# The order of the waits ahead of an instruction: data first, buffer second, in a four-layer graph network

### What is the reference?

```python
def _layernorm(x, axis=-1, eps=1e-5): ...
# layer 0: two-layer MLP, each half followed by a graph attention
h = relu(_layernorm(x));  out = relu(h @ mlp1_w + mlp1_b);  residual = out
out = elu(_gat(relu(out), None, W_fc, a_fc)) + residual        # _gat: softmax over rank-one scores, then elu
out = relu(out @ mlp2_w + mlp2_b);  residual = out
x = x + relu(elu(_gat(relu(out), adj, W_hand, a_hand)) + residual)
# layer 1: 4 heads of rank-one attention with mask, then elu
h = relu(_layernorm(x));  Wh = einsum('bnf,hfd->bhnd', h, W)
x = x + elu(einsum('bhij,bhjd->bhid', softmax(masked(leaky_relu(ei + ej))), Wh))
# layer 2: 4 heads of q.k attention with mask, output projection
h = relu(_layernorm(x));  q, k, v = h @ wq.T + bq, h @ wk.T + bk, h @ wv.T + bv
x = x + softmax(masked(q @ k.T / 8)) @ v @ wo.T + bo
# layer 3: bilinear attention with mask
h = relu(_layernorm(x));  e = leaky_relu((h @ W1) @ (h @ W2).T)
x = x + relu(softmax(masked(e)) @ (h @ W3))
```

### What was edited?

In 59 functions the wait that `claim` or `room` makes is moved from ahead of the data's wait to behind it. `elu`, `b_normalise` and the functions with a single wait stay as they are. `v_l1`, `v_l2` and `y_c` also name the wait for the transposed probabilities ahead of that for the nodes. The number of waits, their semaphores and values, the instructions and the order of the jobs are the same.

```diff
 # TensorE
                 def bx(u, l):
+                    pe.wait_ge(S[f"b{l}_xn_ready"], at(u, 1, 0))
                     psum = claim(f"{l}x", u)
-                    pe.wait_ge(S[f"b{l}_xn_ready"], at(u, 1, 0))
...
                 def v_l1(u):
+                    pe.wait_ge(*taken("1p", u, 1))
+                    pe.wait_ge(*taken("1h", u))
                     psum = claim("1v", u)
-                    pe.wait_ge(*taken("1h", u))
-                    pe.wait_ge(*taken("1p", u, 1))
...
                 def qk(u, name):
-                    psum = claim(name, u)
                     pe.wait_ge(*taken("2x", u))
                     need_split(u, {"2q": "w_q", "2k": "w_k"}[name])
+                    psum = claim(name, u)
...
 # ScalarE
                 def bx_hi(u, l):
+                    act.wait_ge(*full(f"{l}x", u))
                     room(act, f"bin{l}", u, 0)
-                    act.wait_ge(*full(f"{l}x", u))
...
                 def b_e(u):
+                    act.wait_ge(*full("1v", u))
                     room(act, "bE", u)
-                    act.wait_ge(*full("1v", u))
...
 # VectorE
                 def bx_lo(u, l):
+                    dve.wait_ge(S[f"b{l}_hi_ready"], at(u, 1, 0))
                     room(dve, f"bin{l}", u, 1)
-                    dve.wait_ge(S[f"b{l}_hi_ready"], at(u, 1, 0))
...
 # GpSimd
                 def c_whole(u):
 
+                    pool.wait_ge(*taken("3x", u))
                     room(pool, "cw", u)
-                    pool.wait_ge(*taken("3x", u))
```

More of the change, by code:

```diff
@@ L481, in xt @@
                 def xt(u):
-                    psum = claim("xt", u)
+                    pe.wait_ge(S["axn_ready"], at(u, 1, 0))
                     if u == 0:
                         pe.wait_ge(ident_ready, 2)
-                    pe.wait_ge(S["axn_ready"], at(u, 1, 0))
+                    psum = claim("xt", u)
                     transposes(psum, [cols(tile("axn", u), G)[:, g, c * P:(c + 1) * P] for c in range(FC) for g in range(G)]).then_inc(J["xt"].full, 1)
                 def m1(u, j):
-                    psum = claim("m1", u, j)
                     pe.wait_ge(*taken("xt", u))
                     need_split(u, "w_mlp1")
+                    psum = claim("m1", u, j)
                     project(psum, mlp1_w, halves("ain", u), FC, (2 * j, 2 * j + 1)).then_inc(J["m1"].full, 1)
                 def h1(u, g):
-                    psum = claim("h1", u, g)
                     pe.wait_ge(S["m1_ready"], at(u, 2, 1))
                     need_split(u, "w_fc")
+                    psum = claim("h1", u, g)
                     project_long(psum, fc_w, "amid", u, (g,), HID).then_inc(J["h1"].full, 1)
                 def s1(u):
+                    pe.wait_ge(S["a1_diag"], at(u, 1, 0))
                     psum = claim("s1", u)
-                    pe.wait_ge(S["a1_diag"], at(u, 1, 0))
                     nc.tensor.matmul(psum[:, 0:T], ones[:, :], pt_a(u, 0), start=True, stop=True).then_inc(J["s1"].full, 1)
@@ L511, in v1 @@
                 def v1(u, j):
-                    psum = claim("v1", u, j)
                     pe.wait_ge(*taken("p1", u))
                     pe.wait_ge(*taken("h1", u, 1))
+                    psum = claim("v1", u, j)
                     for i in range(2):
@@ L522, in m2 @@
                 def m2(u, j):
-                    psum = claim("m2", u) if j == 0 else bank("m2", u)
                     pe.wait_ge(S["out1_split"], at(u, 2, j))
                     need_split(u, "w_mlp2")
+                    psum = claim("m2", u) if j == 0 else bank("m2", u)
                     for c in (2 * j, 2 * j + 1):
@@ L533, in h2 @@
                 def h2(u):
-                    psum = claim("h2", u)
                     pe.wait_ge(S["m2_ready"], at(u, 1, 0))
                     need_split(u, "w_hand")
+                    psum = claim("h2", u)
                     project_nodes(psum, hand_w, halves("gin", u), FC, range(G), F).then_inc(J["h2"].full, 1)
                 def s2(u):
-                    psum = claim("s2", u)
+                    pe.wait_ge(S["a2_diag"], at(u, 1, 0))
                     if u == 0:
                         pe.wait_ge(consts_ready, 2)
-                    pe.wait_ge(S["a2_diag"], at(u, 1, 0))
+                    psum = claim("s2", u)
                     nc.tensor.matmul(pairs(psum[:, 0:T]), ident_bf[:, :], mask_gt[:, :].unsqueeze(1).to_broadcast([P, G, N]), start=True, stop=False)
@@ L547, in v2 @@
                 def v2(u):
-                    psum = claim("v2", u)
                     pe.wait_ge(*taken("p2", u))
                     pe.wait_ge(*taken("h2", u))
+                    psum = claim("v2", u)
                     for c in range(FC):
@@ L557, in y0 @@
                 def y0(u):
+                    pe.wait_ge(S["a2_f"], at(u, 1, 0))
                     psum = claim("y0", u)
-                    pe.wait_ge(S["a2_f"], at(u, 1, 0))
                     transposes(psum, [cols(tile("ay", u), FC)[:, c, g * N:(g + 1) * N] for g in range(G) for c in range(FC)]).then_inc(J["y0"].full, 1)
                 def bx(u, l):
+                    pe.wait_ge(S[f"b{l}_xn_ready"], at(u, 1, 0))
                     psum = claim(f"{l}x", u)
-                    pe.wait_ge(S[f"b{l}_xn_ready"], at(u, 1, 0))
                     transposes(psum, [cols(tile("bxn", u, l - 1), G)[:, g, c * P:(c + 1) * P] for c in range(FC) for g in range(G)]).then_inc(J[f"{l}x"].full, 1)
                 def f_l1(u):
-                    psum = claim("1f", u)
                     pe.wait_ge(*taken("1x", u))
                     need_fold(u, "fah")
+                    psum = claim("1f", u)
                     project_terms(psum, fah_w, halves("bin1", u), FC).then_inc(J["1f"].full, 1)
                 def nodes(u, l):
-                    psum = claim(f"{l}h", u)
                     pe.wait_ge(*taken(f"{l}x", u))
                     need_split(u, ("w_l1", "w_v")[l - 1])
+                    psum = claim(f"{l}h", u)
                     project_nodes(psum, (l1_w, v_w)[l - 1], halves(f"bin{l}", u), FC, range(G), F).then_inc(J[f"{l}h"].full, 1)
                 def s_l1(u, g):
+                    pe.wait_ge(S["rows_ready"], at(u, 1, 0))
                     psum = claim("1s", u, g)
-                    pe.wait_ge(S["rows_ready"], at(u, 1, 0))
                     nc.tensor.matmul(four(psum[:, :]), ident_bf[:, :], mask_gt[:, :].unsqueeze(1).to_broadcast([P, HEADS, N]), start=True, stop=False)
@@ L586, in bp @@
                 def bp(u, l, g):
+                    pe.wait_ge(S[f"b{l}_norm"], at(u, G, g))
                     psum = claim(f"{l}p", u, g)
-                    pe.wait_ge(S[f"b{l}_norm"], at(u, G, g))
                     transposes(psum, [tile(f"bz{l}", u, g)[:, h * N:(h + 1) * N] for h in range(HEADS)]).then_inc(J[f"{l}p"].full, 1)
                 def v_l1(u):
+                    pe.wait_ge(*taken("1p", u, 1))
+                    pe.wait_ge(*taken("1h", u))
                     psum = claim("1v", u)
-                    pe.wait_ge(*taken("1h", u))
-                    pe.wait_ge(*taken("1p", u, 1))
                     for g in range(G):
@@ L602, in qk @@
                 def qk(u, name):
-                    psum = claim(name, u)
                     pe.wait_ge(*taken("2x", u))
                     need_split(u, {"2q": "w_q", "2k": "w_k"}[name])
+                    psum = claim(name, u)
                     project(psum, {"2q": q_w, "2k": k_w}[name], halves("bin2", u), FC, range(FC)).then_inc(J[name].full, 1)
                 def s_l2(u):
-                    sides = [claim("2s", u, i) for i in range(2)]
                     pe.wait_ge(*taken("2q", u))
                     pe.wait_ge(*taken("2k", u))
+                    sides = [claim("2s", u, i) for i in range(2)]
                     for psum in sides:
@@ L625, in v_l2 @@
                 def v_l2(u):
+                    pe.wait_ge(*taken("2p", u, 1))
+                    pe.wait_ge(*taken("2h", u))
                     psum = claim("2v", u)
-                    pe.wait_ge(*taken("2h", u))
-                    pe.wait_ge(*taken("2p", u, 1))
                     for c in range(FC):
@@ L638, in y_l2 @@
                 def y_l2(u):
-                    psum = claim("2y", u)
                     pe.wait_ge(*taken("2v", u))
                     need_split(u, "w_o")
+                    psum = claim("2y", u)
                     project_nodes(psum, o_w, halves("hd", u), FC, range(G), F).then_inc(J["2y"].full, 1)
                 def x_c(u):
+                    pe.wait_ge(S["cxn_ready"], at(u, 1, 0))
                     psum = claim("3x", u)
-                    pe.wait_ge(S["cxn_ready"], at(u, 1, 0))
                     transposes(psum, [cols(tile("cxn", u), G)[:, g, c * P:(c + 1) * P] for c in range(FC) for g in range(G)]).then_inc(J["3x"].full, 1)
                 def g_c(u):
-                    psum = claim("3g", u)
                     pe.wait_ge(*taken("3x", u))
                     need_fold(u, "bil")
```

(79 more changed lines are left out.)

### Where does the old version spend its time?

How to read it: one execution, slowest core, us unless ns; L and a number is a source line. 1 busy time by engine, 2 the same in 40 slices (tenths; PEclk the granted TensorE clock), 3 DMA queues, 4 the chain that set the end, 5 groups by cost and what they waited for, 6 DMA issues and landing times. The chain is left out here.

```text
span 370.2 us, 7652 instructions; the slowest of 8 cores (366.6 to 370.2 us)
## 1 busy us (share of the span) xinstructions
PE 335.1 (90%) x2536; PEld 305.5 (83%) x2536; DVE 289.2 (78%) x779; ACT 265.5 (72%) x776; POOL 113.9 (31%) x154
## 2 busy tenths in 40 slices
PE   7499999987989999998988998999989999999572
PEld 7488898976979998997877997999988988889371
DVE  5579989899997889987999888897887747773411
ACT  2655686689848998697774797799879858846321
POOL 2020000053151451251425304704453532462110
PEclk9969999999999999999999999999999999999965
DMA  7983000000000000000000000000000000210000
GB/s 160 314 266 121 3 0 2 1 2 1 2 2 2 1 2 2 1 1 2 2 1 0 3 2 2 1 3 0 2 2 2 2 2 8 79 59 28 6 25 28
DMA packets 5510, 10.53 MB, mean 28 GB/s; under 512 B 736, under 2 KB 864, under 8 KB 5472
## 3 DMA queue, kind: packets, MB, share of 16 engines
q1 hardware_dynamic: 5472, 10.04, 9.0%
HBM read 7.94 MB, written 2.10 MB: 27 GB/s over the span
## 5 line engine op out<-in xcount | busy, mean ns | idle before, releaser
L419 PE MATMUL bank<-ident,page 128*128 128x128 f32 x336 | 47.0, 276 | 16.1 <-DVE page L1032 8.2
L419 PEld LDWEIGHTS bank<-ident,page 128*128 128x128 f32 x336 | 37.4, 141 | 21.9 <-issue 20.4
L1323 POOL TENSOR_TENSOR page<-page,stat 128x512 f32<-128x512 f32 x32 | 33.8, 1059 | 41.6 <-DVE stat L1173 25.9
L408 PE MATMUL bank<-page_f32r,mlp_w_hi 128*128 128x256 f32 x128 | 39.0, 305 | 5.9 <-DVE page_f32r L1048 5.3
L409 PE MATMUL bank<-page_f32r,mlp_w_hi 128*128 128x256 f32 x128 | 37.2, 291 | 0.0
L410 PE MATMUL bank<-page_f32r,mlp_w_lo 128*128 128x256 f32 x128 | 37.2, 291 | 0.0
L1032 DVE TENSOR_SCALAR page<-x,stat 128x256 f32<-128x256 f32 x64 | 32.3, 547 | 6.2 <-POOL stat L1300 5.9
L1298 POOL TENSOR_TENSOR stat<-stat,eps_t 128x2 f32<-128x2 f32 x32 | 9.3, 289 | 85.1 <-DVE stat L1027 85.1
L1313 POOL TENSOR_TENSOR page<-page,stat 128x256 f32<-128x256 f32 x16 | 10.0, 628 | 78.6 <-DVE stat L1089 78.6
L408 PEld LDWEIGHTS bank<-page_f32r,mlp_w_hi 128*128 128x128 f32 x128 | 25.5, 199 | 7.3 <-DVE page_f32r L1048 5.8
L1073 DVE SCALAR_TENSOR_TENSOR page<-page,fc_a 128x512 f32<-128x512 f32 x32 | 23.6, 772 | 4.5 <-ACT page L748 3.5
(11 more groups left out here) (210 smaller groups left out, 1155.3 us busy)
## 6 DMA issues: line engine op xcount, KB each, us to landing
x<-in_x SPq DMA_DIRECT2D x8, 256.0 KB, 10.9
out<-x SPq DMA_DIRECT2D x8, 256.0 KB, 2.1
page<-in_w_mlp SPq DMA_DIRECT2D x4, 256.0 KB, 6.9
page<-in_w_fc SPq DMA_DIRECT2D x4, 256.0 KB, 8.0
fc_a<-in_a_fc SPq DMA_DIRECT2D x1, 512.0 KB, 9.7
rows<-in_rows SPq DMA_DIRECT2D x1, 512.0 KB, 10.8
page<-in_w_hand SPq DMA_DIRECT2D x1, 256.0 KB, 9.5
page<-in_w_l1T SPq DMA_DIRECT2D x1, 256.0 KB, 11.3
```

Source lines behind the costliest of these rows:

```text
L408: nc.tensor.matmul(psum, lhs[0], rhs[0], start=start, stop=False)
L419: last = nc.tensor.transpose(psum[:, i * P:(i + 1) * P], s, ident[:, :])
L1323: nc.gpsimd.tensor_tensor(z, z, spread(row_inv(u)[:, g * HEADS:(g + 1) * HEADS]), ALU.mult).then_inc(S[f"b{l}_norm"], 1)
```

### How fast was the old version?

| | us |
|---|---|
| median of 3 runs | 371.57 |
| lowest, highest | 370.22, 385.78 |
| profiled execution, its own time | 372.02 |
| span of its slowest core (first to last instruction) | 370.2 |
| spans of the 8 cores | 366.6 to 370.2 |
| TensorE busy | 335.1 (90%) |
| VectorE, ScalarE, GpSimd busy | 289.2 (78%), 265.5 (72%), 113.9 (31%) |

### Faster or slower?

The kernel needs nearly the same time, 0.47% less.

| | before | after |
|---|---|---|
| median of 13 runs, us | 371.03 | 369.54 |
| ratio (95% interval) | | 0.9953 (0.9936 to 0.9970) |
| profiled execution, its own time, us | 372.02 | 369.54 |
| its slowest core's span, us | 370.2 | 367.7 |

The change makes the kernel faster by 0.47% (0.30 to 0.64), 1.7 us. It touches 60 functions, 26 of TensorE and 34 of the other engines, not 59 as said above. Single executions of either kernel in which a die ran at a lower clock are left out of all comparisons.

A forecast was written before the change was run, and what follows sets the result against it. The prediction took hand-overs between engines to bound the start and tail, and TensorE, over 90% busy in most slices, the middle. Gains of 1.0, 1.0 and 1.7 us gave 371.6 - 3.7 = 367.9 us, range 364.0 to 371.4.

The forecast's parts named there:

- Data in the first place starts 0.07 us sooner: At engine hand-overs: a job whose late signal is the wait named first starts about 0.07 us sooner than if named second.
- The late signal is the data's: In the 59 functions to be changed: data arrives last, so the change puts the late signal first.
- The way to a slower kernel: Middle: banks and pages are late, some 40 hand-overs grow by 0.07 us, about 373 us; slower by over 2% had chance 0.03.
- Start 1.0 us, middle 1.0 us, tail 1.7 us, 3.7 us in all: Whole kernel: gains from hand-overs on the path in three parts, summing to 3.7 us off 371.6 us.
- The start: Latency-bound beginning of the kernel: about 15 hand-overs into changed functions, to gain 1.0 us.
- The middle: Where TensorE is over 90% busy in most slices: another 15 or so hand-overs at its gaps, to gain 1.0 us.
- The tail: From 322.9 us to the end, one unit's layers 2 and 3: some 24 hand-overs at 0.07 us, to gain 1.7 us.

### Why was the prediction right in its outcome, and too large in its size?

**The main cause.** The kernel is faster by 0.47% because the late signal, the data's, now stands in the wait that is attached to the working instruction, and the buffer's, fulfilled long before, in the separate semaphore instruction ahead of it. An engine that stands idle starts 23 ns (ScalarE), 24 ns (VectorE), 42 ns (TensorE) or 68 ns (GpSimd) after a signal to the attached wait, and 84, 94, 106 or 133 ns after one to the separate wait; 143 hand-overs of each core went from the second kind to the first. With an extra fulfilled wait written ahead of the data in 29 further functions the gain was gone (370.96 us), with the same wait written behind the data it stayed (368.21 us). That shows order as the cause, and not the number of waits.

**"Data in the first place starts 0.07 us sooner": right.** The rows gave 0.10 and 0.12 against 0.03 us; after the change the same hand-overs take 0.03 and 0.05 us.

**"The late signal is the data's": right.** Had banks and pages been late, the swap would have moved those hand-overs the wrong way. After it only 6 hand-overs per core have their late signal in the separate place. The way to a slower kernel, by some 40 late banks and pages on the path, is not there.

**"Start 1.0 us, middle 1.0 us, tail 1.7 us, 3.7 us in all": the step that was mis-sized.** The median core gained 2.4 us (367.9 to 365.5).

- The start was the term that was plainly wrong. About 15 hand-overs up to 25 us were to gain 1.0 us. The traces have only 5 there with their late signal in the separate wait, and the same 5 after the change. So there was nothing to gain. The start itself differs by 1.1 us between executions of one kernel (the median core reached the 100th matmul or so at 23.7 and 24.8 us in two of them).
- The middle was too small. Some 15 hand-overs were to gain 1.0 us; about 109 moved there, and between 25 and 308 us every core gained 1.6 us, 0.4 of them before 89 us. With TensorE's functions alone changed it was 0.6 us, with the other engines' alone 1.05 us. So they are worth 0.015 us each on average, a quarter of the 0.06 to 0.07 us by which each became shorter.
- The tail was nearly right where the granted clock did the same. Its 24 hand-overs were to gain 1.7 us between VectorE's last L1180, at 323.6 us, and the end. Cores with 6 to 8 us at 1.2 GHz in that stretch took 44.8 us before and 43.5 after, 1.3 us less. But 3 of 8 cores of the changed kernel stood at 1.2 GHz for 13 to 17 us there and took 45.5 to 46.6 us; before, one of 16 did so. On one of them a stretch at 343 to 347 us made the step with 12 matmuls take 2.84 instead of 1.86 us. On average over 12 executions, 2.4 - 1.6 = 0.8 us are left for start and tail together.

That the sum is not further off is in part luck: the start was counted 1.0 us too high and the middle 0.6 us too low, and the two errors offset each other in part.

**The metric, which the sum left out.** It was summed along one core's chain. The timed one is the slowest of 8, and it spends more time at the lower clock than the cores do on average: 18.5 against 16.0 us before, 20.7 against 16.2 after. It gained 1.9 us where the median core gained 2.4; the difference is barely above the noise. That the longer time at the lower clock is *caused* by the shorter hand-overs is not shown: a stretch at 1.2 GHz that begins at 341 to 346 us stands on 13 of 40 cores in the five kernels whose hand-overs in the tail are shortened in part or in whole, and on none of 24 in the kernel before and in the one with the extra wait ahead of the data, but no run held the clock fixed.

**What is open.** Why the separate wait costs 61 to 70 ns is not shown either. The Trainium skill (Perfetto Trace Analysis, "DVE / Act Engine Instruction (TENSOR_ADD, Activation, etc)") has an instruction decoded and pushed into a wait queue before its semaphore is met. By that, the 23 to 24 ns of an attached wait hold no decoding; no run here took the two apart.

### What carries over to other kernels?

Where an instruction has several waits, find out which of them the compiler attaches to it (here the one written first) and give that place to the signal that comes last; it costs nothing and is worth 0.06 to 0.07 us per hand-over for which an engine stands idle. Do not expect the sum over all such hand-overs: here 143 x 0.063 = 9.0 us of idle time gave 2.4 us of span, about a quarter. A hand-over in the tail (1.5 us for 34, at an equal time at the lower clock) was worth about three times one in the middle (1.6 us for 109), but there a change of the granted clock can take it back. Measure such small steps between two fixed instructions inside a stretch in which the granted clock does not change: there 0.2 us could be told, where whole times need more than ten runs for 0.2%.

### What did the runs show of the hardware that was not expected?

A wait that is already fulfilled is free behind a late one in the source and costs 0.06 to 0.07 us ahead of it, when the engine stands idle. Further, from the 100th to the 2200th of 2536 matmuls the cores of two executions agree within 0.2 us in 284.8 us, while their whole spans differ by up to 4.1 us (366.1 to 370.2): nearly all of the spread of these two executions comes from the first 25 and the last 60 us, the parts in which the granted clock falls (0.86 of full speed in the first 25 us and 0.88 to 0.93 from 308 us on, over the cores of one of them).
